# A GNN and attention layer on one core: the fourth selection matrix of each set is written by GpSimd instead of VectorE

### What is the reference?

```python
# N = 12500 nodes, E = 200000 edges sorted by dst when drawn, C = 256
xn = layernorm(x)
HW = xn @ W
msgs = edge_weight[:, None] * HW[dst]                     # one row of HW for each edge
AHW = segment_sum(msgs, src, num_segments=N)              # summed by src
x = x + (AHW + b) + linear_attention(xn)                  # 8 heads, elu + 1, 256 wide
x = x + moe(layernorm(x))                                 # 8 experts, top 2, 256 -> 512 -> 256
```

### What does the change do?

In each set VectorE writes only the first three selection matrices. GpSimd writes the fourth, with the same two operations on 128 x 128 f32 numbers, after it has started the second gather of the set and before it starts the third. The fourth matrix has four buffers of its own, one for each set of message buffers. TensorE waits for both matrices' semaphores before it works on a set. GpSimd does not wait for its own instruction.

```diff
-        select = sb("select", [P, 2, SET, P], F32, early)
+        select = sb("select", [P, 2, SET - 1, P], F32, early)
+        select_last = sb("select_last", [P, SETS, P], F32, early)
...
             def gather_set(slot):
                 pass_gate()
                 for j in range(SET):
+                    if j == SET // 2:
+                        pool.tensor_scalar(select_last[:, slot % SETS, :], iota_n[:, :], gather_stage[:, slot, SET - 1, 1:2].bitcast(F32),
+                                           gather_stage[:, slot, SET - 1, 2:3].bitcast(F32), ALU.is_equal, ALU.mult).then_inc(s_select_last, 1)
                     pool.indirect_dma_start(
...
             def aggregate(k, slot, first=False):
                 pe.wait_ge(s_select, k + 1)
+                pe.wait_ge(s_select_last, k + 1)
...
                 for j in range(SET):
                     ps = bank[(slot % 2) * 2 + j // 2][:, (j % 2) * C:(j % 2 + 1) * C]
-                    last = nc.tensor.matmul(ps, select[:, slot % 2, j, :], message[:, slot % SETS, j, :], start=True, stop=True)
+                    chosen = select_last[:, slot % SETS, :] if j == SET - 1 else select[:, slot % 2, j, :]
+                    last = nc.tensor.matmul(ps, chosen, message[:, slot % SETS, j, :], start=True, stop=True)
...
                 dve.wait_ge(s_list[slot // SETS], i * 16 + 16)
-                for j in range(SET):
+                for j in range(SET - 1):
                     made = select_tile(slot, j)
                 made.then_inc(s_select, 1)
```

More of the change, by code:

```diff
@@ L387, in gps_layer @@
         s_select = sem("s_select")
+        s_select_last = sem("s_select_last")
         s_agg = sem("s_agg")
```

### What did one profiled run look like?

How to read it: one execution, slowest core, us unless ns; L and a number is a source line. 1 busy time by engine, 2 the same in 40 slices (tenths; PEclk the granted TensorE clock), 3 DMA queues, 4 the chain that set the end, 5 groups by cost and what they waited for, 6 DMA issues and landing times.

```text
span 4245.9 us, 59782 instructions
## 1 busy us (share of the span) xinstructions
PE 3051.4 (72%) x16288; PEld 2385.9 (56%) x16289; DVE 2548.8 (60%) x5535; ACT 602.1 (14%) x1475; POOL 2708.7 (64%) x2752
## 2 busy tenths in 40 slices
PE   5836656467676676667777777776565999999993
PEld 5835555335555555555555555554464666666662
DVE  8867777445555555557888878887564222233325
ACT  8112222120000000000000000000021211212110
POOL 0038888757777777777777777777337777355421
PEclk9997767688989989898999989998655999999996
DMA  5774444354434334444444444444713333233316
GB/s 181 233 250 134 147 147 132 94 184 118 117 120 118 117 118 119 118 120 128 131 129 128 128 129 131 131 128 109 135 43 111 103 100 104 85 108 110 96 62 244
DMA packets 357423, 545.53 MB, mean 128 GB/s; under 512 B 72200, under 2 KB 260876, under 8 KB 357324
## 3 DMA queue, kind: packets, MB, share of 16 engines
q0 software_dynamic: 113584, 277.66, 22.8%
q1 hardware_dynamic: 222362, 246.68, 18.8%
q10 hardware_dynamic: 21378, 19.89, 1.4%
HBM read 404.54 MB, written 136.92 MB: 128 GB/s over the span
## 4 chain that ended last, share of the span: by engine, by line
PE 48%; DVE 11%; issue 11%; DMA 5%; POOL 4%; DVEq 1%; POOLq 0%; SPq 0%; ACT 0%; ACTq 0%
PE bank L1371 14%; PE bank L1573 9%; PE bank L1555 8%; DVE relu_kq L2020 4%; PE bank L1377 4%; DVE acc L1933 3%; PE bank L1474 3%; PE bank L1565 3%; DMA message<-h_table,gather_stage 3%; POOL message L777 2%; PE bank L1452 2%; PE bank L1472 2%; POOL x_sorted L811 2%; PE bank L1547 1%; DVE select L1924 1%
## 5 line engine op out<-in xcount | busy, mean ns | idle before, releaser
L777 POOL DMA_INDIRECT message<-h_table,gather_stage x1660 | 1600.7, 964 | 557.5 <-issue 448.4
L1371 PE MATMUL bank<-message,select 128*128 128x256 f32 x3320 | 907.5, 422 | 376.5 <-issue 310.7
L1933 DVE TENSOR_TENSOR acc<-acc,bank 128x256 f32 x1660 | 698.3, 421 | 595.4 <-PE bank L1371 428.8
L1371 PEld LDWEIGHTS bank<-message,select 128*128 128x128 f32 x3320 | 666.8, 209 | 575.4 <-issue 378.4
L737 POOL DMA_INDIRECT lists<-placed,dest_i x300 | 472.0, 1573 | 360.2 <-DVE dest_i L1809 269.1
L1924 DVE TENSOR_SCALAR select<-iota_n,gather_stage 128x128 f32<-128x128 f32 x1660 | 464.6, 358 | 3.7
L1573 PE MATMUL bank<-w,hid_t 128*128 x1696 | 384.4, 380 | 0.0
L1555 PE MATMUL bank<-w,fx_t 128*128 x848 | 383.6, 595 | 0.2 <-issue 0.2
L1573 PEld LDWEIGHTS bank<-w,hid_t 128*128 128x128 f32 x1696 | 314.7, 191 | 38.5
L2243 DVE TENSOR_TENSOR fy<-bank,b 128x256 f32<-128x256 f32 x212 | 89.9, 424 | 380.6 <-PE bank L1573 380.3
L2234 DVE TENSOR_TENSOR hid<-bank,b 128x512 f32<-128x512 f32 x212 | 146.6, 692 | 262.1 <-PE bank L1555 240.9
(11 more groups left out here) (300 smaller groups left out, 4362.5 us busy)
## 6 DMA issues: line engine op xcount, KB each, us to landing
rows<-block_dram SPq DMA_DIRECT2D x75, 514.5 KB
fx<-x_sorted SPq DMA_DIRECT2D x212, 128.0 KB
message<-h_table,gather_stage POOLq DMA_INDIRECT x1660, 2.8
xt_in<-xt_dram SPq DMA_DIRECT2D x98, 256.0 KB, 2.9
x_sorted<-zeros_list SPq DMA_DIRECT2D x1, 15360.0 KB, 50.3
w<-y_token SPq DMA_DIRECT2D x28, 512.0 KB, 5.9
lists<-zeros_list SPq DMA_DIRECT2D x8, 1664.0 KB, 15.0
read_back<-lists SPq DMA_DIRECT2D x13, 1024.0 KB, 5.5
```

What stands on the lines that cost most here:

```text
L777: pool.indirect_dma_start(out=message[:, slot % SETS, j, :], out_offset=None, in_=h_table, in_offset=Offset(ap=gather_stage[:, slot, j, 0: ...
L1371: last = nc.tensor.matmul(ps, select[:, slot % 2, j, :], message[:, slot % SETS, j, :], start=True, stop=True)
L1933: added = V.tensor_tensor(to, to, ps, ALU.add)
```

### How fast was the old version?

| | before |
|---|---|
| median of 3 runs | 4241.89 us |
| profiled execution, its own time | 4247.55 us |
| its span in the profile | 4245.9 us |
| PE (TensorE) busy | 3051.4 us, 72% |
| DVE (VectorE) busy | 2548.8 us, 60% |
| POOL (GpSimd) busy | 2708.7 us, 64% |
| ACT (ScalarE) busy | 602.1 us, 14% |
| gathers, line 777, POOL, x1660 | 1600.7 us busy, 557.5 us idle before them |
| selection matrices, line 1924, DVE, x1660 | 464.6 us busy, mean 358 ns |
| products, line 1371, PE, x3320 records | 907.5 us busy |
| additions to `acc`, line 1933, DVE, x1660 | 698.3 us busy, 595.4 us idle before them |
| granted TensorE clock, mean | 0.866 |

### What did the forecast say?

The prediction took the edge stage to be bound by GpSimd's issue of gathers. It added 415 x 0.35 = 145 us to 4242 for 4385 us, range 4285 to 4465 us, with chance 0.92 of slower by over 0.2%.

### Faster or slower?

New time over old: 1.0771, so slower.

The changed kernel takes 4567.76 us (median of 8 runs, 4566.18 to 4573.95) against 4241.25 us before (median of 8 runs, 4235.92 to 4249.02). The ratio is 1.0771, with a 95% interval from 1.0759 to 1.0782: 326.5 us more, or 0.787 us for each of the 415 sets.

A forecast was written before the change was run, and what follows sets the result against it.

The forecast's parts named there:

- GpSimd paces the stage: Edge stage: bound by GpSimd's issue of gathers, 1.25 us apiece, 5.0 us a set; TensorE and VectorE wait for it.
- VectorE's relief is worth nothing: Edge stage: taking 415 matrices of about 0.28 to 0.36 us each off VectorE should gain nothing.
- The matrix costs GpSimd 0.35 us: GpSimd's chain in the edge stage: each of 415 added 128 x 128 f32 instructions was taken as 0.35 us.
- VectorE's use of the same memory: Slower case in the edge stage: the instruction takes 0.5 us or is held up by VectorE; then about 210 us added.
- The next gather needs its 0.30 us after the matrix: GpSimd's chain: the gather behind the matrix should still need its 0.30 us gap, making a set about 5.35 us.
- The sum: Whole kernel: 415 x 0.35 = 145 us added to 4242, predicting 4385 us.
- The upper bound of the range: Whole kernel: slowest time allowed, 4465 us, in a range starting at 4285 us.

### Why was the prediction wrong: the direction held, the size of one term did not?

The main cause is the added GpSimd instruction itself. GpSimd paced the edge stage before: it started a gather every 1.25 us (median), and of the 1660 gaps ahead of the gathers only two were longer than 0.32 us. Into this chain came 415 instructions of 0.84 us in the mean. With that instruction added and VectorE's work left whole, the kernel takes 4572.6 us, as slow as the change (4567.8 us) and 1.078 of before. What failed is the price of the instruction: 0.35 us in the prediction, 0.81 us (median) in the trace.

| run: what GpSimd does between gathers 2 and 3 | instruction, median us | its busy and idle before, us | gathers, busy + idle before: change, us | sum, us | measured over before, us |
|---|---|---|---|---|---|
| the change | 0.810 | 348.8 + 15.6 | +24.8 - 65.4 | 323.8 | 326.5 |
| added, VectorE's four kept | 0.810 | 351.9 + 15.6 | +27.7 - 66.4 | 328.8 | 332.8 |
| two constants | 0.644 | 270.5 + 26.9 | +26.4 - 23.9 | 299.9 | 301.4 |
| one comparison with a constant | 0.533 | 224.6 + 26.9 | +24.0 - 22.1 | 253.4 | 251.6 |
| 64 of 128 columns | 0.596 | 264.6 + 15.8 | +22.1 - 68.0 | 234.5 | 234.2 |
| plain copy | 0.295 | 127.5 + 2.3 | +2.5 - 59.3 | 73.0 | 76.5 |

The changes of the gathers are against 1600.7 us busy and 557.5 us idle in the kernel before. In all six kernels the changes of the two groups of GpSimd (POOL) add up to the measured time within 4 us; against the one profiled execution of before (4247.55 us), from which these two numbers come, it is within 7 us. So the added time lies in the edge stage. The sum alone does not say which engine paces it, as idle time counts in it whatever it waits for; that the fixed gaps make up this idle time does.

- **GpSimd paces the stage: right.** Of the idle time before the gathers between 1000 and 2960 us, 416.1 us were "issue", and the 53.4 us put down to TensorE were 175 times the same 0.305 us. So GpSimd did not wait for TensorE in this stretch, although TensorE was busy for more of the span (72% against 64%). Even a copy of 0.295 us put between two gathers made the kernel 76.5 us slower; an engine with slack would have absorbed it. That TensorE waits for GpSimd is less plain in the kernel before: between 1000 and 2900 us only 61.4 us of its idle time ahead of the products is put down to gathers, and 549.8 us to "issue". After the change it is 482.6 us for gathers.
- **VectorE's relief is worth nothing: nearly right.** With the fourth matrix taken off VectorE and given to nobody, the kernel takes 4230.4 us, 0.2% less than the 4239.8 us beside it (interval of the ratio 0.997 to 0.9991). The gain does not come from the end of VectorE's turn, for the idle time before the gathers is unchanged (557.5 and 557.1 us); the gathers' instructions are shorter, 955 instead of 964 ns in the profiled executions. In the kernel before, gathers during which VectorE wrote a matrix took 0.995 us in the mean and the others 0.948 us. The Trainium skill, page "SBUF — State Buffer", section "SBUF: two separate sides", says that certain VectorE instructions hold a port pair which GpSimd needs to write its descriptors, and that the loser waits; the trace agrees, with these 0.047 us, and with gathers that VectorE's additions from PSUM do not lengthen (0.948 us in the 522 during which only an addition ran).
- **The matrix costs GpSimd 0.35 us: wrong, and this is the step that failed.** It was taken from a cast (0.286 us) and an affine select (0.333 us) of the same size. The instruction has a median of 0.810 us. It is hardly held up: its minimum is 0.799 us. VectorE's use of the same memory, offered as a reason for 0.5 us, makes little: the 147 instructions during which VectorE wrote a matrix took 0.903 us in the mean and the other 268 took 0.806 us, which is 14 us of the 348.8. It is not the place either: a plain copy there takes 0.295 us, as the cast did, and costs the kernel 76.5 us. What is dear is in the instruction: its columns cost 3.3 ns each with both operations and numbers per row (64 columns fewer, 0.214 us less). With two constants in place of the numbers per row it takes 0.17 us less, but the gap behind it grows by 0.10 us; without the product it takes another 0.11 us less. One comparison with a constant alone takes 0.533 us. Why that is 0.24 us over a copy stays open: no run told the comparison from the kind of instruction. Each of these four variants ran once; in each the median of the 415 instructions is within 0.01 us of the shortest.
- **The next gather needs its 0.30 us after the matrix: wrong, by 54 us.** The gap behind the matrix is 0.17 to 0.18 us. Against that the gather's instruction behind it takes 1.01 instead of 0.95 us. In sum over the stage the idle time before gathers fell by 65.4 us: some 54 us in these gaps and some 11 us in waits for the lists of edges, one of which, 11.3 us near the end, was gone. Their busy time rose by 24.8 us. With the predicted 0.35 us and all else as measured, about 120 us would have been added instead of 145, so this error hid a part of the other.
- **The sum.** The 145 us predicted were 415 x 0.35. With the measured busy and idle times it is 348.8 + 15.6 + 24.8 - 65.4 = 323.8 us, of 326.5 measured. The upper bound of the range, 4465 us, allowed for about 0.54 us an instruction, and no row stood behind that limit.

The Trainium skill, page "GPSIMD Engine Reference", section 4.1 "Engine selection", puts GpSimd at about half of VectorE's speed for elementwise work with two inputs and calls work with one input "roughly line-rate". The traces show two prices for work with one input: from 128 columns (0.295 us) to 3584 (3.174 us) a column of a copy costs 0.83 ns, and a column of this instruction costs 3.3 ns. GpSimd takes 0.810 us for it where VectorE takes 0.341 us, so for this instruction the phrase does not hold, and the measurement decides.

The granted TensorE clock between 1000 and 1800 us fell from 0.90 to 0.83 of full speed; both are means over stretches at its two levels, 1.2 and 2.4 GHz. It reads as a consequence: TensorE now stands waiting for gathers (228.7 us of that stretch, against 36.2 before), and GpSimd has no gap in it that is longer than the usual 0.30 us, so a slower TensorE does not hold it up. No run held the clock and the pace apart.

```profile
1000.00:1800.00 800.00, 554.33 (x2225) 444.83 (x2224) 457.35 (x1312) 67.39 (x120) 606.72 (x635) 0.90 0.40 118
```

```profile
1000.00:1800.00 800.00, 532.06 (x1904) 419.32 (x1904) 365.55 (x984) 57.23 (x102) 647.57 (x680) 0.83 0.34 101
```

These are the windows of the kernel before and of the kernel after (length; busy us and instructions of PE, PEld, DVE, ACT, POOL; granted clock; DMA share; GB/s). In the same 800 us GpSimd is busier and starts fewer gathers (544 against 635), and every other engine does less.

### What carries over to other kernels?

An engine that only starts transfers can be the one that paces a stage: look at how regularly its instructions start (here every 1.25 us), not at its busy share (64%). A gap that the profile puts down to another engine is a wait only where it is longer than the gaps that are always there. Before work is moved to it, take the price of exactly that kind of instruction, with its operations and its per-row numbers; the price of a copy of the same size would have been wrong by a factor of 2.7 here (0.295 against 0.810 us). A range for a price that has no row of its own kind has to be much wider upwards than 0.5 us for 0.35.

### What did the runs show of the hardware that was not expected?

- On GpSimd a `tensor_scalar` over 128 x 128 f32 took 0.810 us with two operations and per-row numbers, 0.644 us with two constants, 0.533 us with one operation and a constant; a copy took 0.295 us. VectorE does the first in 0.341 us (median).
- Between two gathers' instructions GpSimd stands still for 0.30 us, in 1658 of 1660 cases to within 0.02 us. With a copy or the matrix between them the gap behind it is 0.17 us, and with a comparison with constants 0.27 us. So a short instruction between two gathers is partly free: the copy costs 76.5 us for 415 x 0.307 = 127.5 us of busy time.
- Some of VectorE's instructions lengthen the gathers' instructions on GpSimd. In the kernel before, a gather took 0.948 us in the mean without a matrix of VectorE in the same time, 0.958 us with one, and 1.107 us where an attention instruction on `act_kq` fell into the same gather too. That attention instruction without a matrix did nothing (0.947 us in 131 gathers).
